# Quantised feed-forwards: means taken off on ScalarE, halves started earlier, steps reordered

## The chip, the cores and the metric

The kernel runs on one core of one Trainium2 chip, once per run. The metric is the device time of the run in microseconds; smaller is better. The engines of the core are TensorE (PE), VectorE (DVE), ScalarE (ACT), GpSimd (POOL) and SyncE (SP, which only issues transfers here). Each engine works through its own instructions strictly in order and waits on semaphores for the others.

## The reference

Four blocks, each a gated cross-attention and a gated feed-forward on x (8 batches, 128 tokens, 128 features) with a context of 77 tokens a batch:

```python
x = x + jnp.tanh(g_xattn[0]) * _L0_xattn_ref(_layernorm(x, axis=-1), ctx_1024, ...)
x = x + jnp.tanh(g_ffn[0]) * _L0_ffn_ref(_layernorm(x, axis=-1), ...)
x = x + jnp.tanh(g_xattn[1]) * _L1_xattn_ref(_layernorm(x, axis=-1), ctx_1024, ctx_1024, ...)
x = x + jnp.tanh(g_ffn[1]) * _L1_ffn_ref(_layernorm(x, axis=-1), ...)
...
```

The second feed-forward (L1, 128 -> 512 -> 128) quantises activations per token to 8 bits and weights to -1, 0, 1:

```python
def _act_quant(x):
    scale = 127.0 / jnp.clip(jnp.max(jnp.abs(x), axis=-1, keepdims=True), 1e-05)
    xq = jnp.clip(jnp.round(x * scale), -128.0, 127.0) / scale
gate = jax.nn.silu(_bitlinear(x, w_gate))
up = _bitlinear(x, w_up)
return _bitlinear(gate * up, w_down) 
```

The third feed-forward (L2, 128 -> 352 -> 128, the same gating) rounds activations and weights to FP4 in blocks of 16:

```python
scale = jnp.maximum(jnp.max(jnp.abs(xb), axis=-1, keepdims=True) / 6.0, 1e-12)
xn = xb / scale
q = _GRID[jnp.searchsorted(_MID, jnp.abs(xn))] * jnp.sign(xn) * scale
```

## The kernel before

Everything stays in SBUF; x is X[128 tokens, 8 batches, 128 features]. The eight batches go in two halves of four (HB), so that one half can be normalised while the other is still being added. The stages l = 0 to 7 are attention and feed-forward by turns; l = 3 is the second feed-forward, l = 5 the third. Each engine has one program, written out by hand in the order of its queue; the semaphores carry counts.

A layer norm is made in three steps: VectorE takes statistics per batch (bn_stats, bn_aggr: stats_of, mean_and_variance, lines 975 to 988), POOL raises variance plus epsilon to -1/2 (rsqrt, line 546), and VectorE subtracts the mean and multiplies (normalise, line 990, four 128x128 steps a half, s_z_ready).

*Second attention and second feed-forward (l = 2, 3).* The attention runs in four units of two batches. On VectorE unit k's scores are reduced and shifted, then divide, update and stats_of_unit follow for older units (loop at line 1224). In the pass k = 4 first_half() normalises the first half for l = 3 and takes its largest value; the rest of the 8-bit quantiser (z_scale, z_inverse, z_times, z_codes, lines 1263 to 1293) comes after the attention for both halves together. TensorE then transposes the codes, ScalarE evacuates them to ZCT, and gate_up1 makes two matmuls a batch. Per batch: ScalarE's silu1, VectorE's inner1 (product) and top1 (largest value); per pair of batches five small steps (largest1, guarded1, inverse1 with two, code_scale1); ScalarE's scale1 rounds, transpose_h1 turns it on TensorE, codes1 makes bf16 codes (VectorE for batches 0 to 5, ScalarE for 6 and 7), down1 makes the down product, update1 adds it to X. POOL makes the block keys of the fourth attention (block_keys(H3, ...), line 623) during that stage.

*Third feed-forward (l = 5).* After the third attention's products, VectorE adds them (line 1452), takes statistics of both halves, normalises, and makes FP4 numbers per half: fp4_numbers has largest value of blocks of 16, scale, negated scale, inverse, product, with a wait between each. ScalarE takes absolute values (f4_abs), fp4_round rounds in two steps, POOL multiplies by the scale (fp4_times_scale), TensorE transposes, ScalarE evacuates, and the gate and up matmuls run in f32 for batches 0 to 7. inner2 is the product; each pair of batches is then quantised again in the same way, transposed (h2), and multiplied by the down weights (down2). The fillers keep_busy(n, bank) are matmuls whose result nobody reads.

*Fourth attention (l = 6).* The same attention with eight units of one batch; its first_half normalises the first half for l = 7 and takes its largest value.

The order around the change, on VectorE before (lines 1454 to 1463):

```python
normalise(5, 0)
fp4_z(0)
normalise(5, 1)
fp4_round(0, HB * P // 16)
fp4_z(1)
fp4_round(1, HB * P // 16)
for b in range(4):
    inner2(b)
fp4_inner(0)
```

## Time and profile before

| | |
|---|---|
| runs | 292.24, 289.65, 291.63 us; median 291.63 |
| profiled execution, its own time | 291.97 us |
| its span, first to last instruction | 290.2 us, granted TensorE clock 0.918 |
| busy in the span | PE 230.3 (79%), DVE 201.9 (70%), ACT 129.7 (45%), POOL 65.2 (22%) |
| transfers | 5.70 MB, mean 20 GB/s, nearly all in the first fifth |

Busy times are shares of the whole span, over stages with different limits. PE's busy time holds fillers too, and pipelined matmuls, whose ends are modelled. A row of a timeline gives the start, the length, engine, line, operation, output <- input, shape, count, and in brackets the idle time before it with the engine that ended it.

### The profile page before, as it was taken

The numbers are of one execution on the slowest core, as the hardware profiler recorded it, in microseconds if no ns is written. First come the engines' busy times: TensorE is split into PE (matmuls) and PEld (weight loads), VectorE is DVE, ScalarE is ACT, GpSimd is POOL, SyncE is SP. The second block draws the span as 40 slices with busy tenths as digits, with TensorE's granted clock in tenths as the row PEclk, the third lists the DMA queues.
The fourth block names the chain that finished last, engine by engine and source line by source line (L and its number), as shares of the span: only waits on it lengthen the run. The fifth ranks groups of instructions, "written<-read, shape, count | busy, mean of one in ns | idle before, by whom it ended". The sixth has DMA issues, their size and how long they took to land. (4 is left out here: it accounts for less than half of the span.)

```text
span 290.2 us, 4018 instructions
## 1 busy us (share of the span) xinstructions
PE 230.3 (79%) x1431; PEld 159.2 (55%) x1433; DVE 201.9 (70%) x551; ACT 129.7 (45%) x226; POOL 65.2 (22%) x88
## 2 busy tenths in 40 slices
PE   7798666687998964777996498659789999886986
PEld 3556443363687720454694287348346878762455
DVE  4774979995664668977558818996385878457682
ACT  7429755566446335561320333324345465530740
POOL 4101250064993017013103110241100001004000
PEclk9958887779999997799979599798999999999999
DMA  6463013012220000000000000000000000000002
GB/s 190 118 175 102 2 13 30 7 6 15 15 14 3 2 1 0 0 2 1 0 2 0 0 0 2 0 1 0 2 1 0 2 0 2 0 2 0 1 0 72
DMA packets 25851, 5.70 MB, mean 20 GB/s; under 512 B 17789, under 2 KB 25575, under 8 KB 25831
## 3 DMA queue, kind: packets, MB, share of 16 engines
q1 hardware_dynamic: 25830, 5.45, 9.6%
q8 instruction: 11, 0.18, 0.3%
q14 instruction: 10, 0.07, 0.1%
HBM read 4.23 MB, written 0.52 MB: 16 GB/s over the span
## 5 line engine op out<-in xcount | busy, mean ns | idle before, releaser
L550 POOL TENSOR_SCALAR veps<-meanvar 128x4 f32<-128x4 f32 x16 | 4.1, 253 | 145.2 <-DVE meanvar L978 145.2
L1561 PE MATMUL SB<-identb 128*128 128x512 bf16 x115 | 29.8, 388 | 3.5 <-DVE H L1441 2.7
L1203 DVE TENSOR_REDUCE mxu<-SB 128x8 f32<-128x616 f32 x24 | 18.1, 794 | 20.3 <-PE SB L1747 20.3
L668 ACT ACTIVATE HQ<-TB 128x512 f32<-128x512 f32 (+1 forms) x36 | 17.6, 524 | 28.2 <-PE TB L1760 27.0
L1777 PEld LDWEIGHTS OB<-VC,HQ 128*128 128x128 f32 x240 | 28.0, 193 | 1.8 <-issue 1.7
L1777 PE MATMUL OB<-VC,HQ 128*128 128x27 f32 (+2 forms) x240 | 28.1, 270 | 0.7 <-ACT HQ L668 0.7
L1561 PE MATMUL OB<-identb 128*128 128x512 bf16 x95 | 26.2, 424 | 2.2 <-POOL identb L544 2.2
L993 DVE TENSOR_SCALAR Z<-X,meanvar,rstd 128x128 f32<-128x128 f32 x64 | 17.8, 341 | 9.9 <-POOL rstd L552 9.9
L1760 PE MATMUL TB<-ident,SP 128*128 128x128 f32 x120 | 17.4, 276 | 4.1 <-ACT HQ L668 4.1
L1561 PEld LDWEIGHTS SB<-identb 128*128 128x128 bf16 x115 | 11.1, 100 | 13.1 <-DVE H L1441 2.8
L1209 DVE TENSOR_TENSOR SP<-SB,mxu 128x616 f32<-128x616 f32 x24 | 17.9, 788 | 0.0
L1561 PEld LDWEIGHTS OB<-identb 128*128 128x128 bf16 x95 | 9.6, 107 | 14.0 <-issue 5.3
L1760 PEld LDWEIGHTS TB<-ident,SP 128*128 128x128 f32 x120 | 13.4, 143 | 7.0 <-issue 6.6
L822 ACT ACTIVATE SP<-SP 128x616 f32<-128x616 f32 x24 | 16.0, 709 | 2.5 <-DVE SP L1209 2.5
L973 DVE TENSOR_REDUCE hm<-H 128x1 f32<-128x512 f32 (+1 forms) x22 | 14.9, 681 | 3.0 <-ACT H L939 2.6
L552 POOL TENSOR_TENSOR rstd<-veps,minus_half 128x4 f32<-128x4 f32 x16 | 16.6, 1038 | 1.3
L668 ACT ACTIVATE ZT<-TB 128x512 f32<-128x512 f32 x12 | 7.2, 596 | 17.4 <-PE TB L1577 17.2
L557 POOL TENSOR_TENSOR KB<-A,hmask 128x154 f32<-128x154 f32 (+1 forms) x16 | 9.3, 614 | 15.6 <-DVE H L1297 8.0
L1186 DVE RECIPROCAL rcu<-OB 128x16 f32<-128x16 f32 x12 | 3.0, 250 | 13.0 <-PE OB L1777 13.0
L901 ACT ACTIVATE HQ<-HQ 128x704 f32<-128x704 f32 (+1 forms) x6 | 4.4, 733 | 15.7 <-DVE HQ L1424 15.7
L987 DVE BATCH_NORM_STATS2 stats<-X 128x6 f32<-128x128 f32 x48 | 10.5, 281 | 1.4 <-DMA X<-in_x 1.0
L1747 PE MATMUL SB<-KB,TMP 32*128 32x154 f32 (+1 forms) x128 | 9.6, 392 | 1.8 <-DVE SP L1209 1.8
(335 smaller groups left out, 512.8 us busy)
## 6 DMA issues: line engine op xcount, KB each, us to landing
X<-in_x SPq DMA_DIRECT2D x2, 256.0 KB, 3.5
C<-in_ctx SPq DMA_DIRECT2D x1, 308.0 KB
WF<-in_L_ffn_w_gate SPq DMA_DIRECT2D x2, 128.0 KB, 3.1
WF<-in_L_ffn_w_up SPq DMA_DIRECT2D x2, 128.0 KB, 2.8
WF<-in_L_ffn_w_gate SPq DMA_DIRECT2D x1, 256.0 KB, 2.8
WF<-in_L_ffn_w_up SPq DMA_DIRECT2D x1, 256.0 KB, 3.3
WF<-in_L_ffn_w_down SPq DMA_DIRECT2D x1, 256.0 KB, 4.4
WIN<-in_L_ffn_W_in SPq DMA_DIRECT2D x1, 256.0 KB
```

The costliest lines, as they stand in the source:

```text
L552: v.tensor_tensor(rstd[:, b], veps[:, b], minus_half[:, b], ALU.pow).then_inc(s_rstd, 1)
L668: act(dst, src, ACT.Copy).then_inc(name, 1)
L822: act(part, part, ACT.Exp).then_inc(s_a_exp, 1)
L973: return v.tensor_reduce(dst, src, axis, ALU.max, apply_absolute_value=True)
L987: step(v.bn_stats(stats[:, b, :], X[:, b, :]))
L993: ts(Z[:, b, :], X[:, b, :], meanvar[:, b, 0:1], rstd[:, b:b + 1], ALU.subtract, ALU.mult).then_inc(s_z_ready, 1)
L1203: step(v.tensor_reduce(most(i), hd.piece_of_scores(SB4, i), AX.X, ALU.max))
L1209: tt(SP[:, u % 2, at:at + PIECE].rearrange("p (j h s) -> p j h s", j=rows, s=S), hd.piece_of_scores(SB4, i), most(i).unsqueeze(3).to_broad ...
L1561: mm(bank_[:, :], identb[:, :], identb[:, :].unsqueeze(1).to_broadcast([P, 4, P]), start=True, stop=True)
L1747: last = mm(SBK[j][:, i * hd.cols:(i + 1) * hd.cols], QT[q, b, :], kb[q, b, :, :].rearrange("p h s -> p (h s)"), start=True, stop=True)
L1760: last = tr(TB[(3 * n + t) % 2][:, (k - k0) * P:(k - k0 + 1) * P], SP[:, u % 2, k * P:(k + 1) * P], ident[:, :])
L1777: last = mm(OB[0][:, at:at + k], PTT[:, u % 2, i * hd.ch + c, :], vc[:, u * hd.ub + i, c, 0:k], start=(c == 0), stop=(c == hd.ch - 1), ski ...
```

## The change

On VectorE normalise(3, g) and normalise(5, g) go. ScalarE takes the mean off instead, with the sign turned, and nothing is multiplied by the inverse deviation at that place; the deviation goes into the guards of the quantisers (POOL makes its positive power as well) and into the later scale factors:

```diff
+            def rsqrt_and_guard(l, g, least, name):
+                step(v.tensor_scalar(vtiny[:, b], meanvar[:, b, 1], EPS, least * least, ALU.add, ALU.mult))
+                settle()
+                v.tensor_tensor(dtiny[:, b], vtiny[:, b], plus_half[:, b], ALU.pow).then_inc(name, 1)
+                step(v.tensor_scalar(veps[:, b], meanvar[:, b, 1], EPS, None, ALU.add))
+                settle()
+                v.tensor_tensor(rstd[:, b], veps[:, b], minus_half[:, b], ALU.pow).then_inc(s_rstd, 1)
...
-            rsqrt(3, 0)
-            rsqrt(3, 1)
+            block_keys(H3, KT3, KB3, hmask3, s_kb3, 4, range(0, 6))
+            rsqrt_and_guard(3, 0, 1e-5 / 127.0, s_f1_tiny)
+            block_keys(H3, KT3, KB3, hmask3, s_kb3, 4, range(6, B))
+            rsqrt_and_guard(3, 1, 1e-5 / 127.0, s_f1_tiny)
             eng.wait_ge(s_wf1_code, 1)
             v.memset(H2P[0][:, :, I0:384], 0.0).then_inc(s_pads, 1)
-            eng.wait_ge(s_h_ready, 8)
-            block_keys(H3, KT3, KB3, hmask3, s_kb3, 4)
```

ScalarE (less_mean takes four activations; early_f1 and weights_f2 run in the attention's pass k = 4, before and after the output evacuation):

```diff
+            def less_mean(l, g):
+                for b in range(g * HB, (g + 1) * HB):
+                    eng.wait_ge(s_ln_aggr, 2 * HB * l + b + 1)
+                    act(Z[:, b, :], X[:, b, :], ACT.Identity, scale=-1.0,
+                        bias=meanvar[:, b, 0:1]).then_inc(s_z_ready, 1)
...
-            silu1(range(0, 6))
+            z_codes_transposed(0)
+            silu1(range(0, 1))
+            less_mean(3, 1)
+            silu1(range(1, 4))
             scale1(0)
+            z_codes_transposed(1)
+            silu1(range(4, 6))
+            scale1(1)
             silu1(range(6, 8))
-            for pair in range(1, 4):
-                scale1(pair)
-            for b in (6, 7):
...
+            codes1(range(2, 4))
+            scale1(2)
+            codes1(range(4, 6))
+            scale1(3)
+            codes1(range(7, 8))
...
             act(be[:, 1, :], be[:, 0, :], ACT.Exp, accum_out=bm[:, 1:2]).then_inc(s_bt_exp, 1)
+            nc.scalar.preload_act_table(ACT.Silu)
...
-            for g in range(2):
-                f4_abs(g, HB * P // 16)
-            nc.scalar.preload_act_table(ACT.Silu)
-            for g in range(2):
-                z_transposed(5, g)
+            less_mean(5, 0)
+            f4_abs(0, HB * P // 16)
+            less_mean(5, 1)
+            z_transposed(5, 0)
+            f4_abs(1, HB * P // 16)
+            silu2(range(0, 2))
+            z_transposed(5, 1)
+            silu2(range(2, 4))
```

VectorE: first_half moves ahead of divide in both attentions; the product with the scale f4s of the third feed-forward's first half is made here, that of its second half on POOL, and the last product is made in two halves; for l = 3 it is the whole first half of the quantiser; a pair takes two small steps; the orders of both feed-forwards are new:

```diff
+                    if k == hd.units:
+                        first_half()
                     if 1 <= k <= hd.units:
                         divide(k - 1)
...
-                    if k == hd.units:
-                        early = first_half()
...
+            def first_half_f1():
+                times = z_times(0, z_inverse(0, z_scale(0, largest_z(0))))
+                z_codes(0, times)
+                factors1(0)
...
             for p in range(1, 4):
                 inner1(2 * p)
                 top1(2 * p)
                 inner1(2 * p + 1)
+                top = top1(2 * p + 1)
+                if p == 1:
+                    codes1(0)
+                guarded = guarded1(p, top)
+                code_scale1(p, guarded)
+                if p == 1:
+                    codes1(1)
             update1(0)
+            codes1(6)
             stats_of(4, 0, XR[3] + HB)
+            update1(1)
             normalise(4, 0)
-            update1(1)
             stats_of(4, 1, XR[4])
...
+            added4(0)
+            stats_of(5, 0, XR[4] + 1)
+            added4(1)
+            top_a = fp4_top(0)
+            token_stats(5, 4)
+            token_stats(5, 5)
+            spread_a = fp4_spread(0, top_a)
+            token_stats(5, 6)
+            inverse_a = fp4_inverse(0, spread_a)
+            token_stats(5, 7)
+            fp4_numbers(0, inverse_a)
+            mean_and_variance(1)
+            fp4_z_scale(0)
+            fp4_round(0, HB * P // 16)
...
+            for q in range(1, 4):
+                top = fp4_top(2 + q)
+                scale = fp4_scale(2 + q, top)
+                inverse = fp4_inverse(2 + q, scale)
+                fp4_numbers(2 + q, inverse)
+                fp4_round(2 + q - 1, NB4)
+                if q < 3:
+                    inner2(2 * q + 2)
+                    inner2(2 * q + 3)
+            added5(0)
+            fp4_round(5, NB4)
+            for i in range(2):
...
+            normalise(6, 0)
+            added5(1)
+            normalise(6, 1)
```

TensorE: the transposes of later weights and of the first half's codes go into the attention's last passes; fillers and gates are placed anew:

```diff
+            gate_up1(range(0, 2))
+            eng.wait_ge(s_x_ready, XR[3])
+            keep_busy(8, OB[1])
+            gate_up1(range(2, 4))
+            keep_busy(4, OB[1])
+            transpose_z_codes(1)
+            gate_up1(range(4, 6))
+            keep_busy(4, OB[1])
             transpose_h1(range(0, 2))
             gate_up1(range(6, 8))
             for p in range(1, 4):
                 down1(range(2 * p - 2, 2 * p))
+                if p == 1:
+                    keep_busy(4, OB[1])
+                if p == 2:
+                    eng.wait_ge(s_h_ready, 13)
+                    keep_busy(6, SBK[0])
                 transpose_h1(range(2 * p, 2 * p + 2))
...
-            keep_busy(12, OB[0])
-            for g in range(2):
-                transpose_z(5, g, 1 + g, ZQ, s_f4_done)
-                if g == 0:
-                    keep_busy(13, OB[0])
+            keep_busy(26, OB[0])
+            transpose_z(5, 0, 1, ZQ, s_f4_done)
             for b in range(B):
+                if b == 2:
+                    transpose_z(5, 1, 2, ZQ, s_f4_done)
```

## Rows read from the trace of the kernel before

**Rows 1.** Chain that ended last: start us, length us, what; its first piece.
```profile
262.24 0.03 issue
```
**Rows 2.** Stretches: us, busy PE, PEld, DVE, ACT, POOL, granted clock, DMA, GB/s.
```profile
109.00:130.00 21.00, 13.17 (x80) 7.68 (x80) 18.34 (x54) 12.35 (x19) 5.96 (x10) 0.84 0.00 1
...
182.00:201.00 19.00, 13.84 (x78) 10.69 (x79) 16.54 (x30) 5.52 (x12) 6.11 (x6) 0.82 0.00 0
```
**Rows 3.** Timeline of VectorE, end of the second attention.
```profile
96.65 0.26 DVE L1186 RECIPROCAL rcu<-OB 128x16 f32<-128x16 f32 x1 [3.34 <-PE OB L1777]
...
104.78 0.69 DVE L1273 TENSOR_TENSOR ZQ<-Z,qi 128x512 f32<-128x512 f32 x1
```
**Rows 4.** Timeline of POOL, end of the second attention and second feed-forward.
```profile
93.71 1.04 POOL L552 TENSOR_TENSOR rstd<-veps,minus_half 128x4 f32<-128x4 f32 x1
...
110.92 5.32 POOL L557 TENSOR_TENSOR KB<-A,hmask 128x308 f32<-128x308 f32 x8 [7.98 <-DVE H L1297]
```
**Rows 5.** Timeline of ScalarE, the same stretch.
```profile
94.50 0.47 ACT L827 ACTIVATE OT<-OB,bv 128x256 f32<-128x256 f32 x1 [0.70 <-PE OB L1787]
98.36 0.47 ACT L827 ACTIVATE OT<-OB,bv 128x256 f32<-128x256 f32 x1 [3.38 <-PE OB L1787]
...
108.77 1.26 ACT L860 ACTIVATE SG<-SB,gs 128x512 f32<-128x512 f32 x2 [0.54 <-PE SB L1862]
```
**Rows 6.** Timeline of TensorE, third feed-forward.
```profile
163.42 1.12 PE L1577 MATMUL TB<-ident,ZQ 128*128 128x128 f32 x4 [6.20 <-POOL ZQ L642]
...
169.20 0.60 PE L1966 MATMUL SB<-WF2T,ZT 128*128 128x256 f32 x2
...
170.48 0.62 PE L1966 MATMUL SB<-WF2T,ZT 128*128 128x256 f32 x2
```
**Rows 7.** Timeline of ScalarE, third attention and third feed-forward.
```profile
142.72 0.59 ACT L668 ACTIVATE HQ<-SB 77x512 f32<-77x512 f32 x1 [0.86 <-PE SB L1607]
...
165.28 1.28 ACT L915 ACT_TABLE_LOAD   x1
166.58 0.60 ACT L668 ACTIVATE ZT<-TB 128x512 f32<-128x512 f32 x1
```
**Rows 8.** Timeline of VectorE, third feed-forward.
```profile
154.67 0.75 DVE L1452 SCALAR_TENSOR_TENSOR X<-SB,tg,X 128x512 f32<-128x512 f32 x1 [0.54 <-PE SB L1950]
...
190.58 0.89 DVE L1424 TENSOR_TENSOR HQ<-H,f4i 128x704 f32<-128x704 f32 x1
...
194.03 1.96 DVE L1433 SCALAR_TENSOR_TENSOR HQ<-HQ,HC 128x704 f32<-128x704 f32 x1
...
206.02 1.12 DVE L993 TENSOR_SCALAR Z<-X,meanvar,rstd 128x128 f32<-128x128 f32 x4 [1.47 <-POOL rstd L552]
```
**Rows 9.** Timeline of VectorE, second feed-forward and the norm behind it.
```profile
114.93 0.67 DVE L1324 SCALAR_TENSOR_TENSOR cs<-cr,us 128x2 f32<-128x2 f32 x1
...
118.28 0.15 DVE L1324 SCALAR_TENSOR_TENSOR cs<-cr,us 128x2 f32<-128x2 f32 x1
...
126.75 1.12 DVE L1335 SCALAR_TENSOR_TENSOR X<-OB,co,X 128x128 f32<-128x128 f32 x4
...
130.66 1.11 DVE L993 TENSOR_SCALAR Z<-X,meanvar,rstd 128x128 f32<-128x128 f32 x4 [1.47 <-POOL rstd L552]
```
**Rows 10.** Groups by form on ScalarE: count | busy us, mean ns | idle before.
```profile
L668 ACT ACTIVATE OT<-OB 128x128 f32<-128x128 f32 x8 | 2.2, 271 | 3.9 <-PE OB L1787 3.9
```
**Rows 11.** Timeline of TensorE, transposes of pairs in the second feed-forward.
```profile
116.70 1.97 PE L1871 MATMUL TB<-ident,HQ 128*128 128x128 f32 x8 [1.39 <-ACT HQ L867]
...
127.12 1.04 PE L1871 MATMUL TB<-ident,HQ 128*128 128x128 f32 x8
```
**Rows 12.** Timeline of TensorE and VectorE, end of the fourth attention.
```profile
258.54 0.49 PE L1794 MATMUL OB<-W3T,OT 128*128 128x128 f32 x2 [0.37 <-ACT OT L668]
...
259.11 0.69 DVE L973 TENSOR_REDUCE pm<-Z 128x1 f32<-128x512 f32 x1
259.71 0.34 DVE L1178 SCALAR_TENSOR_TENSOR X<-OB,tg,X 128x128 f32<-128x128 f32 x1
```

More of the change, by code:

```diff
@@ L797, in _, with attention @@
                      TBb[k % 2][:, 0:HT].rearrange("p (b d) -> p b d", d=P), s_wf1t)
-            def attention(l, hd, qscale, qbias, obias, units_before):
+            def less_mean(l, g):
[3 more added lines that the diff above has]
+                        bias=meanvar[:, b, 0:1]).then_inc(s_z_ready, 1)
+            def attention(l, hd, qscale, qbias, obias, units_before, early=None, between=None):
                 for g in range(2):
@@ L822, in attention @@
                             act(part, part, ACT.Exp).then_inc(s_a_exp, 1)
+                    if k == hd.units and early is not None:
+                        early()
                     if k >= 2:
@@ L829, in attention @@
                             evac(OT[:, 0:hd.ub, :], src, s_a_ote)
+                    if k == hd.units and between is not None:
+                        between()
                     if k < hd.units:
@@ new lines, in fp4_top, with fp4_scale @@
+            def fp4_top(n):
+                at, src = fp4_blocks(n)
+                if n < 2:
+                    eng.wait_ge(s_z_ready, 10 * HB + HB * (n + 1))
+                else:
+                    eng.wait_ge(s_h_ready, 14 + 2 * (n - 2) + 2)
+                return step(absmax(f4a[:, at], src))
+            def fp4_scale(n, done):
+                at, _ = fp4_blocks(n)
+                eng.wait_ge(s_dve_step, done)
+                eng.wait_ge(s_f4_done, n - 1)
+                return step(ts(f4s[:, at], f4a[:, at], 1.0 / 6.0, 1e-12, ALU.mult, ALU.max))
@@ new lines, in per_token, with by_token, fp4_spread @@
+            def per_token(t, n):
+                return t[:, hb(n)].unsqueeze(2).to_broadcast([P, HB, P // 16])
+            def by_token(t, n):
+                return t[:, fp4_blocks(n)[0]].rearrange("p (b k) -> p b k", b=HB)
+            def fp4_spread(n, done):
+                eng.wait_ge(s_f4_tiny, n + 1)
+                eng.wait_ge(s_dve_step, done)
+                return step(stt(by_token(f4m, n), by_token(f4a, n), 1.0 / 6.0, per_token(dtiny, n),
+                                ALU.mult, ALU.max))
@@ new lines, in fp4_z_scale, with fp4_inverse, fp4_numbers @@
+            def fp4_z_scale(n):
+                eng.wait_ge(s_rstd, 10 + n + 1)
+                return step(tt(by_token(f4s, n), by_token(f4m, n), per_token(rstd, n), ALU.mult))
+            def fp4_inverse(n, done):
+                at, _ = fp4_blocks(n)
+                eng.wait_ge(s_dve_step, done)
+                return step(v.reciprocal(f4i[:, at], (f4m if n < 2 else f4s)[:, at]))
+            def fp4_numbers(n, done):
+                at, src = fp4_blocks(n)
+                nb = at.stop - at.start
+                eng.wait_ge(s_dve_step, done)
+                tt(F4N[:, at.start * 16:at.stop * 16].rearrange("p (k s) -> p k s", s=16), src,
@@ L1489, in first_half_f3 @@
                 eng.wait_ge(s_z_ready, 15 * HB)
-                return step(absmax(pm[:, 1:2], half(Z, 0), AX.XY))
+                step(absmax(pm[:, 1:2], half(Z, 0), AX.XY))
             attention(6, H3, H1.units, first_half_f3)
```

328 lines of the change are left out of this document (161 added, 167 removed).

## The prediction

> **What bounds the kernel now.** I read four views in this order: the chain that ended last, the table of stretches, the timelines engine by engine of each stretch that the change touches, and the groups by form for prices. The chain begins only at 262.24 us [rows 1], in the fourth feed-forward, which the change leaves alone apart from its entry; so it says nothing here. Before it, each stage hands its result to the next, and the timelines say what is awaited. The stretches [rows 2] show that no engine is full in the second feed-forward (109 to 130) nor in the last part of the third (182 to 201): VectorE is busiest (18.34 of 21.00 and 16.54 of 19.00 us), and TensorE is granted 0.84 and 0.82 of its clock, so it spends part of both stretches at the half level (1.2 GHz). Three places stand still. (a) At the end of the second attention VectorE waits 3.34 us for the last unit's values [rows 3], while the first half's statistics are long there; POOL had begun their power at 93.71 [rows 4], and yet the first SiLU runs at 108.77 [rows 5]. (b) In the third feed-forward TensorE waits 6.20 us for the first quantised half, at 163.42, and the first gate matmul starts at 169.20 [rows 6]; in between ScalarE loads a table and evacuates the half only at 166.58 [rows 7]. (c) After that VectorE runs the FP4 quantiser in series with TensorE and POOL, to 206.02, where the last half of the next attention's input is normalised [rows 8].
>
> Times below are places in this trace; what comes later moves with them.
>
> **End of the second attention and the first half of the second feed-forward.** normalise(3, g) disappears from VectorE (1.1 us a half, as [rows 9]). ScalarE instead takes the negated difference from the mean, four 128x128 activations a half. Such a one without a bias is 0.27 us [rows 10]; a bias column is estimated at 0.1, so 0.3 to 0.4 each, 1.2 to 1.6 a half; I take 1.2. They start when ScalarE has evacuated the last probabilities and the statistics are there (93.8), end at 95.0, and put the output evacuation of 94.50 [rows 5] off by 0.5, which TensorE covers with the values of the last unit until 96.6. VectorE now does, before the last divide: largest value 0.69, two small steps 0.35, the product 0.69 [rows 3], the codes 0.43 and four small factors 0.55, that is 2.7 with the gaps, from 95.0 to 97.8. The divide stood at 96.65 [rows 3], so the last unit is 1.2 late.
>
> POOL makes it later. The block keys of the fourth attention, eight in 5.32 us [rows 4], go into POOL's queue around the two powers, which are now two a half (1.04 each [rows 4]): the last two keys run at about 96.1 to 97.4, just when VectorE makes the product and codes. In the trace a VectorE step of 128x2 with two SBUF inputs took 0.67 us where it ran under such keys [rows 9]; the same step took 0.15 at 118.28 [rows 9], with POOL idle. The bounds are 0 (VectorE comes first) and 1.3 (it waits for both); POOL and VectorE come free within 0.1 of each other and the keys run back to back, so I take 0.9.
>
> With that d = 0.9, ScalarE's last output evacuation, 98.36 before [rows 5], is at 99.5 + d; it then evacuates three weights (1.0) and the first half's codes (0.6), so the first gate runs at 101.7 + d and the first SiLU at 102.3 + d, against 108.77: 6.5 less d.
>
> **The ring of the second feed-forward.** Most of that lead is given back, because the second half's quantising (3.4 us) now lies between the inner products on VectorE, and because order costs: codes1(0) stands ahead of the code scale of pair 1, and on ScalarE codes of pair 1 stand ahead of the scaling of pair 2, and so on, so each pair goes TensorE, ScalarE, TensorE in turn. Laid out with the durations of before: transposes of pair 0 at 111.7 + d (116.70 before [rows 11]); pair 1 at 117.9 + d, after its products (2.5), codes1(1), two gates, the first down product and four fillers; pair 2 at 121.8 + d (evacuation 1.15, scaling 1.3, six fillers); pair 3 at 124.25 + d (127.12 before [rows 11]). Seven small steps and three code evacuations leave VectorE. The tail shortens: update 0 is done early, so from codes1(6) at 125.5 there are statistics 1.3, update 1 (1.3, over POOL's power) and the normalisation 1.1; it starts at 128.2 + d, against 130.66 [rows 9], where before first update, statistics and power stood in a row from 126.75 [rows 9]. Gain 2.45 - d = **1.55**; bounds 2.45, and -1.5 where four transpose groups run at the half level (1.97 for eight against 1.04 [rows 11], 0.93 each).
>
> **Third attention.** It is unchanged, but the SiLU table load moves up, behind the small Exp. It is 1.28 us [rows 7], from 141.86 (the evacuation of the probabilities started at 142.72 after 0.86 idle [rows 7]) to 143.14, and that evacuation then starts 0.43 late; TensorE waits for it. **-0.43.** Rules speak against both moves to ScalarE. The Trainium skill (ScalarE: Activation LUTs, Rules for kernel authors) budgets about 2.7 us for a switch of table; the row shows less than half, and by the page this term would be -1.85. The same section would leave an addition on VectorE; no row has these activations, and by its slope and bias cost (What ACT_TABLE_LOAD costs) four would be 1.27 us, an estimate that takes under 0.1 a half off the sum.
>
> **Third feed-forward.** Before the last statistics of the first half ScalarE is idle: differences by 155.05, during the second added half at 154.67 [rows 8]. The largest values run at 155.45 to 156.1; two statistics, the spread step (0.2 by its size; no row has the broadcast form, bounds 0.15 and 0.7 as [rows 9]) and the inverse give numbers at 158.15; absolute value 0.63, rounding 1.4, and the product with the scale is done on VectorE (0.69) instead of on POOL: 161.0. TensorE has 26 fillers up to 160.2 and keeps its clock; transposes and evacuation (ScalarE is free, no table) give the first gate at 162.35, against 169.20: 6.85. The second half is ready at 166.2, transposed between gates, and each gate needs 1.3 us (169.20 and 170.48 [rows 6]). From here VectorE bounds: it used to wait before its inner products, and now fills that with quantising. Laid out in order: numbers of pair 1 at 169.9, pair 2 at 172.75, pair 3 at 177.8, pair 4 at 182.8 (before: L1424 started at 190.58 [rows 8]). Six negations (0.1 to 0.2 each) go; the inner product becomes three-operand, estimated 0.05 dearer, -0.3 in all. Then VectorE waits: added5(0) stands ahead of the last rounding and needs the down product behind POOL's scaling of pair 3 (1.4) and TensorE's transposes: 184.55 to 187.05. That wait costs 2.5, and would have been filled by the rounding (1.8). Update and statistics 2.1, rounding 1.8 (before one step of it took 1.96 at 194.03 [rows 8], under POOL's scaling; that collision goes), two half products 1.0: 191.9. Two transposes, evacuation and down product take 1.8, added5(1), statistics and POOL's power 3.5: the last normalisation starts at 197.25, against 206.02: 8.8, less 0.3: **8.5**; bounds 5.5 (the spread steps at their dear end, two gates at the half level, pair 4's transposes slow) and 9.5.
>
> **Fourth attention.** Its first half normalisation and largest value (1.1 and 0.69 [rows 9, 12]) move ahead of the last divide, into a wait. The last update ran at 259.71, behind the largest value, but TensorE's output product had ended at 259.03 [rows 12]. **+0.65**, carried to the end; without that cover it costs nothing more than before.
>
> **Sum.** 1.55 - 0.43 + 8.5 + 0.65 = 10.3. TensorE has idle pieces of 2 to 3 us in the new order (around the sixth gate of the third feed-forward, before its last transposes, and between pairs of the second); such gaps precede the half level at the 0.82 of [rows 2]. I allow 0.9 for it, one transpose group's 0.93 [rows 11]: 9.4. The profiled execution's own time is 291.97 us, 290.2 of them span and 1.8 around it: 282.6. It lies 0.3 above the median of 291.63, so I say **282.5**.
>
> **Rivals.** (1) *Only the third feed-forward pays.* The order of codes before scaling, POOL's keys and a lower clock use up the second's 1.55: 284 to 285.5. For it: the ring goes through three engines by turns, and its gain has the wider bounds. Against: 6.5 us of head start must be lost whole. (2) *VectorE's wait moves rather than goes.* In the third feed-forward every fp4 step, and added5(0) ahead of the rounding, become waits, and its 8.5 shrinks to 4: 287. For it: VectorE has no slack from 163 to 184; against: its work there is made of steps with rows, and less than before. (3) *Slower: TensorE at the half level.* The two stretches hold 13.17 and 13.84 us of TensorE work [rows 2]; if all ran at the half level on the path, 27 us were added, 309 in the end; it decides from a third of that (9.4). Against it: TensorE has as many fillers as before or more, and a third more at the half level than 0.84 and 0.82 already contain is far. (4) *The differences hide nothing*, because ScalarE is late at both places: then about -0.43 + 0.65 and the cheaper quantiser, 289 to 292. Against: ScalarE waits for the statistics in both.
>
> **How the numbers follow.** Forecast (279 to 284) 0.64; rival 1 0.18; rival 2 0.08; rival 3 0.05; rival 4 0.05. The likeliest gives 282.5. The range takes in rivals 1 and 2 and both upper bounds (2.5 - 0.43 + 9.5 + 0.65 = 12.2: 279.6, and another 0.6 for the scatter of runs): 279.0 to 287.5. One per cent is 2.9 us, about what can be told from no change; faster 0.92, same 0.04, slower 0.04.
>
> **What would show it.** First SiLU of the second feed-forward near 103; the divide before it near 98.7, with VectorE's product longer than 0.69 if POOL holds it; transposes of pair 3 near 125; the first gate of the third 8.4 us nearer the start; VectorE idle about 2.5 us before added5(0); granted clock above 0.82 in both stretches. The forecast is wrong if the third feed-forward, from the end of the attention's product to the last normalisation, is less than 6 us shorter, or if the second ends later than before.

## The result, and the profile after

| kernel | median us | range | ratio to the kernel before in the same runs |
|---|---|---|---|
| before | 293.95 | 289.64 to 303.4 (20 runs) | |
| after | 287.11 | 281.4 to 290.9 (20 runs) | 0.9701 [0.9649, 0.9753] |
| after, once more, in a later session | 286.0 | 283.96 to 287.75 (6 runs) | 0.9839 [0.9795, 0.9883] |

The change makes the kernel faster, by 3.0% in the first comparison and 1.6% in the second, with an interval from 1.2 to 2.05%. The ratios compare the runs within 1.5% of each kernel's fastest, in the first comparison only three of after's 20 (281.4 to 284.22); the medians of all runs give 0.977 and 0.982. So the gain is nearer to 2% than to 3%. The forecast was 9.4 us of 291.97, or 3.2%, with 282.5 us against 291.63. On the first comparison 0.9701 of 291.63 is 282.9, on the second 0.9839 of it is 286.9. The trace of after is of its longest execution (290.9 us, span 289.1), so a second trace of it (span 282.2) stands beside the first.

Cut at the same events of the timelines, the traces look as follows. m is the start of the last unit's maxima in the second attention; SiLU is the first SiLU of the second feed-forward, counted from m; FF2 goes from m to the normalisation for the third attention; A3 from there to the first added half; FF3 from there to the last normalisation for the fourth attention; A4 from there to the normalisation behind it. Each stage has its length in us and, behind a stroke, its mean granted clock. The rest behind A4 is 27.9 to 28.0 us in every kernel. Each row is one execution. m itself lies between 80.65 and 84.82, as stretches at TensorE's half level (pieces, below) fall differently ahead of it: the same code up to m took 84.11 us at a mean clock of 0.86 in before and 80.65 at 0.89 in third_only.

| trace | SiLU | FF2 | A3 | FF3 | A4 | span |
|---|---|---|---|---|---|---|
| before | 24.66 | 46.55 / 0.93 | 21.40 / 0.92 | 53.96 / 0.87 | 56.24 / 1.00 | 290.2 |
| after | 19.57 | 47.51 / 0.89 | 19.85 / 1.00 | 47.41 / 0.93 | 61.61 / 0.86 | 289.1 |
| after, second trace | 19.56 | 47.37 / 0.89 | 19.86 / 1.00 | 47.39 / 0.93 | 57.11 / 0.94 | 282.2 |
| third_only | 25.69 | 47.71 / 0.89 | 21.86 / 0.92 | 47.41 / 0.93 | 61.69 / 0.86 | 287.2 |
| second_only | 19.14 | 45.78 / 0.96 | 19.41 / 1.00 | 53.75 / 0.87 | 55.62 / 1.00 | 285.6 |
| table_later | 20.09 | 46.54 / 0.89 | 19.40 / 1.00 | 47.41 / 0.93 | 59.91 / 0.89 | 282.4 |
| ring | 19.14 | 43.32 / 0.95 | 24.33 / 0.80 | 46.51 / 0.96 | 56.79 / 0.97 | 281.0 |
| fill_gates | 19.57 | 44.53 / 0.96 | 19.86 / 1.00 | 46.42 / 1.00 | 66.02 / 0.79 | 288.2 |
| add_last | 20.23 | 45.19 / 0.92 | 19.86 / 1.00 | 46.06 / 0.93 | 58.37 / 0.91 | 278.7 |
| fill_att | 19.56 | 47.36 / 0.89 | 19.85 / 1.00 | 47.41 / 0.93 | 55.62 / 1.00 | 282.1 |
| fill_att_again | 19.57 | 44.54 / 0.96 | 19.85 / 1.00 | 47.42 / 0.93 | 57.22 / 0.94 | 280.4 |
| late8 | 20.22 | 45.19 / 0.92 | 19.86 / 1.00 | 47.41 / 0.93 | 58.78 / 0.94 | 280.7 |
| best1 | 19.14 | 43.31 / 1.00 | 21.03 / 0.92 | 45.74 / 1.00 | 56.87 / 0.97 | 278.3 |
| best2 | 18.44 | 42.62 / 1.00 | 21.02 / 0.92 | 45.39 / 0.96 | 55.93 / 0.97 | 274.8 |

Read the first three rows. FF3 pays 6.6 us, and at least 6.5 in every trace that has its new code. A3 is 1.5 shorter, because before had a piece at the half level there. FF2, which was to give 1.55, takes 0.8 to 1.0 more. And A4, which the change touches at one place only, takes 0.9 to 5.4 us more. From m to the end of A4 the two traces of after are thus 1.8 and 6.4 us shorter than before. Of the 8.0 us by which the second trace's span is shorter, 1.6 lie ahead of m and so come from where the half-level pieces fell in that execution. The clock says which stages: here are stretches of after, in the columns of [rows 2] (us, busy PE, PEld, DVE, ACT, POOL, granted clock, DMA share, GB/s).

```profile
105.00:131.00 26.00, 20.50 (x109) 11.31 (x108) 18.29 (x52) 14.99 (x27) 1.79 (x5) 0.85 0.00 1
...
174.00:181.50 7.50, 6.46 (x22) 5.50 (x22) 6.43 (x11) 1.47 (x3) 2.78 (x2) 0.54 0.00 0
...
199.60:225.50 25.90, 22.47 (x166) 14.91 (x166) 16.56 (x30) 11.70 (x22) 0.00 (x0) 1.00 0.01 2
225.50:229.00 3.50, 3.50 (x20) 2.53 (x19) 1.61 (x5) 1.94 (x4) 0.00 (x0) 0.52 0.00 0
229.00:245.50 16.50, 15.02 (x135) 12.81 (x127) 12.16 (x28) 9.48 (x21) 1.27 (x2) 1.00 0.01 1
245.50:260.00 14.50, 14.13 (x61) 11.56 (x61) 5.11 (x19) 3.98 (x8) 0.19 (x1) 0.53 0.01 1
```

In the fourth attention (the last four lines) two stretches of 3.5 and 14.5 us run at the half level (1.2 GHz), although TensorE was busy for 22.47 of the 25.90 us ahead of the first and 15.02 of the 16.50 ahead of the second, with no single wait over 0.94 us in the first of the two. third_only, whose fourth attention is that of before, has its low pieces at the same two places:

```profile
222.60:227.00 4.40, 4.40 (x28) 3.45 (x27) 2.54 (x7) 1.91 (x4) 0.00 (x0) 0.61 0.00 0
243.00:259.32 16.32, 15.95 (x72) 12.67 (x72) 5.02 (x20) 4.59 (x9) 1.26 (x2) 0.58 0.01 1
```

The second trace of after, the same kernel, has two shorter ones at other places, 46 and 53 us behind its last norm at 197.13, where the first had them 26 and 46 behind:

```profile
197.13:243.00 45.87, 40.61 (x321) 30.24 (x320) 30.34 (x62) 23.07 (x46) 1.26 (x2) 1.00 0.01 1
243.00:246.50 3.50, 3.50 (x17) 2.39 (x17) 2.81 (x9) 1.56 (x3) 0.00 (x0) 0.60 0.00 0
246.50:250.00 3.50, 3.39 (x26) 2.88 (x24) 0.79 (x3) 0.28 (x1) 0.00 (x0) 0.91 0.00 0
250.00:254.24 4.24, 3.70 (x13) 2.27 (x14) 1.34 (x9) 2.16 (x3) 1.26 (x2) 0.60 0.02 4
```

So the pieces change from one execution of a kernel to the next. The execution of before that was traced did the same work at the full level (2.4 GHz) throughout:

```profile
206.00:262.00 56.00, 49.57 (x378) 36.53 (x378) 35.16 (x81) 26.98 (x53) 2.30 (x4) 1.00 0.01 1
```

VectorE's timeline of after answers [rows 3, 8, 9] (start, length, instruction, in brackets the idle time before it and what ended it):

```profile
97.28 1.06 DVE L1320 TENSOR_TENSOR ZQ<-Z,qi 128x512 f32<-128x512 f32 x1
98.38 0.81 DVE L1324 TENSOR_SCALAR HC<-ZQ 128x512 bf16<-128x512 f32 x1
...
99.60 0.22 DVE L1235 RECIPROCAL rcu<-OB 128x16 f32<-128x16 f32 x1
...
115.65 0.69 DVE L1368 TENSOR_SCALAR HC<-TB 128x512 bf16<-128x512 f32 x1 [2.58 <-PE TB L1988]
...
181.00 0.53 DVE L1515 SCALAR_TENSOR_TENSOR H<-SB,SG 128x352 f32<-128x352 f32 x1 [0.90 <-ACT SG L953]
...
188.56 0.75 DVE L1527 SCALAR_TENSOR_TENSOR X<-OB,tg,X 128x512 f32<-128x512 f32 x1 [2.78 <-PE OB L2100]
...
193.27 1.12 DVE L1042 TENSOR_SCALAR Z<-X,meanvar,rstd 128x128 f32<-128x128 f32 x4
196.05 0.75 DVE L1527 SCALAR_TENSOR_TENSOR X<-OB,tg,X 128x512 f32<-128x512 f32 x1 [1.66 <-PE OB L2100]
...
199.59 1.12 DVE L1042 TENSOR_SCALAR Z<-X,meanvar,rstd 128x128 f32<-128x128 f32 x4 [1.47 <-POOL rstd L560]
```

The old 3.34 us in front of the divide [rows 3] are used. A new wait stands at 115.65 (for the transposes of the first code pair), and the two for down products, 0.61 and 0.30 us before, are 2.78 and 1.66 (188.56 and 196.05). The two first lines are long because of POOL (answers [rows 4]):

```profile
97.09 1.81 POOL L576 TENSOR_TENSOR KB<-A,hmask 128x308 f32<-128x308 f32 x2
```

ScalarE (answers [rows 5, 7]): the four differences take 1.26 us, the first SiLU runs at 104.39, and the table load (143.18) now stands in front of the evacuation of the probabilities.

```profile
94.78 1.26 ACT L822 ACTIVATE Z<-X,meanvar 128x128 f32<-128x128 f32 x4
...
104.39 0.69 ACT L894 ACTIVATE SG<-SB,gs 128x512 f32<-128x512 f32 x1 [1.25 <-PE SB L1970]
...
143.18 1.28 ACT L934 ACT_TABLE_LOAD   x1
144.47 0.59 ACT L687 ACTIVATE HQ<-SB 77x512 f32<-77x512 f32 x1
```

TensorE (answers [rows 6, 11]): eight transposes at 1.87, 1.50 and 1.27 us, the first gate of the third feed-forward at 162.06, and the seventh at the half level (1.22 for what took 0.70) after 3.08 us of idleness.

```profile
114.55 1.87 PE L1988 MATMUL TB<-ident,HQ 128*128 128x128 f32 x8
...
122.12 1.50 PE L1988 MATMUL TB<-ident,HQ 128*128 128x128 f32 x8
...
128.27 1.27 PE L1988 MATMUL TB<-ident,HQ 128*128 128x128 f32 x8 [0.21 <-ACT HQ L901]
...
162.06 0.70 PE L2091 MATMUL SB<-WF2T,ZT 128*128 128x256 f32 x2 [0.69 <-ACT ZT L687]
...
175.03 1.22 PE L2091 MATMUL SB<-WF2T,ZT 128*128 128x256 f32 x2 [3.08 <-DVE H L1515]
...
193.33 0.83 PE L2100 MATMUL OB<-WD2T,A 128*128 128x128 f32 x6
...
194.33 1.68 PE L2100 MATMUL OB<-WD2T,A 128*128 128x128 f32 x12
```

### The profile page after: what moved, and what is told of

Its sections match the earlier page's. It is cut to its first block and busy times, and to the rows that moved or that the text cites. A ratio compares the mean times of both kernels' runs of the same rounds, so it can differ in the third digit from the quotient of the medians.

```text
span 289.1 us, 4045 instructions
## 1 busy us (share of the span) xinstructions
PE 239.6 (83%) x1436; PEld 165.4 (57%) x1436; DVE 197.1 (68%) x528; ACT 135.9 (47%) x245; POOL 70.8 (25%) x96
## 3 DMA queue, kind: packets, MB, share of 16 engines
q1 hardware_dynamic: 25830, 5.45, 9.6%
## 5 line engine op out<-in xcount | busy, mean ns | idle before, releaser
L1878 PEld LDWEIGHTS OB<-VC,HQ 128*128 128x128 f32 x240 | 30.6, 208 | 2.0 <-issue 2.0
L1662 PE MATMUL SB<-identb 128*128 128x512 bf16 x112 | 30.7, 410 | 0.9 <-ACT H L988 0.9
L1878 PE MATMUL OB<-VC,HQ 128*128 128x27 f32 (+2 forms) x240 | 30.6, 283 | 0.8 <-ACT HQ L687 0.8
L1662 PE MATMUL OB<-identb 128*128 128x512 bf16 x101 | 28.3, 428 | 2.2 <-POOL identb L552 2.2
L1861 PE MATMUL TB<-ident,SP 128*128 128x128 f32 x120 | 19.5, 301 | 3.4 <-ACT HQ L687 3.4
L1861 PEld LDWEIGHTS TB<-ident,SP 128*128 128x128 f32 x120 | 15.3, 157 | 6.5 <-issue 6.1
L1042 DVE TENSOR_SCALAR Z<-X,meanvar,rstd 128x128 f32<-128x128 f32 x48 | 13.4, 341 | 5.8 <-POOL rstd L560 5.8
L560 POOL TENSOR_TENSOR rstd<-veps,minus_half 128x4 f32<-128x4 f32 x12 | 13.1, 1090 | 1.0
L1036 DVE BATCH_NORM_STATS2 stats<-X 128x6 f32<-128x128 f32 x44 | 9.6, 280 | 1.4 <-DMA X<-in_x 1.1
L1678 PE MATMUL TB<-ident,Z 128*128 128x128 f32 x40 | 6.7, 294 | 3.8 <-DVE Z L1042 3.7
```

Of the source, the lines that this page charges most:

```text
L560: v.tensor_tensor(rstd[:, b], veps[:, b], minus_half[:, b], ALU.pow).then_inc(s_rstd, 1)
L1042: ts(Z[:, b, :], X[:, b, :], meanvar[:, b, 0:1], rstd[:, b:b + 1], ALU.subtract, ALU.mult).then_inc(s_z_ready, 1)
L1662: mm(bank_[:, :], identb[:, :], identb[:, :].unsqueeze(1).to_broadcast([P, 4, P]), start=True, stop=True)
L1861: last = tr(TB[(3 * n + t) % 2][:, (k - k0) * P:(k - k0 + 1) * P], SP[:, u % 2, k * P:(k + 1) * P], ident[:, :])
L1878: last = mm(OB[0][:, at:at + k], PTT[:, u % 2, i * hd.ch + c, :], vc[:, u * hd.ub + i, c, 0:k], start=(c == 0), stop=(c == hd.ch - 1), ski ...
```

## The experiments

**Each half of the change alone, and after once more.** third_only is before with the change of the third feed-forward and of the table load ahead of it; second_only is before with the rest, the earlier first half of the fourth attention included. In after_again nothing is changed. The core of third_only's edit (second_only is after with these lines turned round):

```diff
-            rsqrt(5, 0)
-            rsqrt(5, 1)
+            rsqrt_and_guard(5, 0, 1e-12, s_f4_tiny)
...
-            nc.scalar.preload_act_table(ACT.Silu)
-            for g in range(2):
-                z_transposed(5, g)
-            silu2(range(0, 6))
+            less_mean(5, 0)
+            f4_abs(0, HB * P // 16)
+            less_mean(5, 1)
+            z_transposed(5, 0)
```

> The changed kernel once more, for a second profile. Lengths between markers on VectorE, before to after so far: from the first maximum of the second attention's last unit to the normalisation of the third attention's first half 46.55 to 47.51; from there to the first added half of the third feed-forward 21.40 to 19.85; from there to the last normalisation before the fourth attention 53.96 to 47.41; from there to the last normalisation before the fourth feed-forward 56.24 to 61.61; rest 27.94 to 27.9. Theory A (the loss of 5.4 in the fourth attention is TensorE's half level in that one execution, not its order): 55.5 to 56 where the granted clock there is 1.00, the total then near 281 to 284. Theory B (the new order of the fourth attention costs it): 60 or more again, at full clock too.

> Only the third feed-forward is changed; the second, and the place of the first half in both attentions, are as before. Theory A (the third feed-forward carries the gain): ratio 0.970 to 0.980, its stretch 53.96 to 45.5 to 47.5, nothing else shorter. Theory B (the second carries half): ratio 0.985 or more.

> Only the second feed-forward is changed, and the place of the first half in both attentions; the third feed-forward is as before. Theory A: the stretch from the second attention's last unit to the third attention's first normalised half stays within 1 us of 46.55, and the ratio is 0.995 to 1.005, of it 0.65 us from the fourth attention. Theory B (the prediction's 1.55): the stretch is 45.0 or less and the ratio 0.988 to 0.994.

Measured against before: third_only 0.9934 [0.9900, 0.9968], second_only 0.9921 [0.9887, 0.9955]. Together the halves make 1.45%, after's 1.6% of the same session within the noise. In third_only the stretch came as its theory A said and the ratio as theory B did; in second_only the stretch (45.78) is theory A's and the ratio theory B's; after_again's A4 (57.11 at 0.94) lies between its two. The traces say more than the totals: the new FF3 is worth 6.55 us in third_only as in after (47.41), but A4 pays most of it back (61.69, clock 0.86, against 56.24), in a kernel whose fourth attention is that of before. So the low clock in A4 needs no edit there, and the moved first half doesn't bring it by itself: second_only has 55.62 at the full level with it. All eight traces with the new FF3 and no fillers inside A4 have low pieces there, neither of the two with the old FF3 has. That links A4's clock to the work ahead, but it rests on one execution each of before and second_only. The second feed-forward shows how far one execution differs from another: third_only has before's code there, and took 47.71 at 0.89 for 46.55 at 0.93. Each half by itself is worth 0.7 to 0.8%.

**table_later.** The load of the Silu table goes behind the differences of the third feed-forward.

```diff
             act(be[:, 1, :], be[:, 0, :], ACT.Exp, accum_out=bm[:, 1:2]).then_inc(s_bt_exp, 1)
-            nc.scalar.preload_act_table(ACT.Silu)
...
             less_mean(5, 1)
+            nc.scalar.preload_act_table(ACT.Silu)
             z_transposed(5, 0)
```

> The SiLU table of the third feed-forward is loaded after the second less_mean there instead of behind the small Exp of the third attention. The prediction's term: 0.43 us shorter than the changed kernel between the normalisation of the third attention's first half and the first added half, and the first gate of the third feed-forward no later after that, since ScalarE stands idle for 1.77 us there. Rival (TensorE covers the load, its wait comes from elsewhere): the same length, 19.85 at full clock.

A3 fell from 19.85 to 19.40 us and FF3 stayed at 47.41, so the load costs 0.45 where after has it and nothing where ScalarE waits for the quantiser. The evacuation comes 1.26 us behind the small Exp (138.15 in that trace) and not 1.71:

```profile
139.41 0.59 ACT L687 ACTIVATE HQ<-SB 77x512 f32<-77x512 f32 x1 [0.86 <-PE SB L1708]
```

third_only, which has the load at after's place and before's clock of 0.92, needs 0.46 more there than before. Whole: 0.9757 [0.9712, 0.9803] beside 0.9839 [0.9795, 0.9883] for after in the same session. That is some 2.4 us, but the two intervals touch, and by the means of all six runs of each (284.8 and 285.9) it is 1.1. The trace accounts for 0.45; the rest isn't explained by this edit. With four to ten runs each, none of the single edits to after (this one, ring, fill_gates, add_last, fill_att, late8) is told from after by its total alone: their intervals overlap after's. What is read below is read from stages.

**ring.** The first two code evacuations on VectorE go behind the code scale of the third pair.

```diff
                 top = top1(2 * p + 1)
-                if p == 1:
-                    codes1(0)
                 guarded = guarded1(p, top)
                 code_scale1(p, guarded)
-                if p == 1:
+                if p == 2:
+                    codes1(0)
                     codes1(1)
```

> After with one change of order on VectorE in the second feed-forward: the evacuations of the first two code pairs no longer stand ahead of the inner products of the third pair. In the changed kernel VectorE stood 2.58 us before the first of them. If that order is what gives the head start back, the stretch from the last unit's maxima to the next norm falls from 47.4 to 45.5 to 46.5 us and the first three pairs' transposes come 1 to 2 us earlier. If the half clock of the stretch is what gives it back, it stays at 47.0 to 47.7 with three pieces of low clock as before.

```profile
113.30 1.27 DVE L1368 TENSOR_SCALAR HC<-TB 128x512 bf16<-128x512 f32 x2
```

The wait is gone (no bracket), and FF2 takes 43.32 us, under both ranges of the expectation. Not all of the 4.2 us to after is order: fill_gates and fill_att_again have after's own code in this stage and needed 44.53 and 44.54, because only one early piece of it ran at the half level. The wait in front of the first code pair is 1.28 us in fill_gates. Between these kernels and ring lie 1.2 us, of which 0.43 stand ahead of the first SiLU, where the order is the same. Order is thus worth 0.8 to 1.2 us at a clock of 0.95 to 0.96, and the half level the other 3.0. In this execution A3 gave the gain back (24.33 at 0.80). Whole: 0.9783 [0.9688, 0.9878].

**fill_gates.** Ten fillers where TensorE waits in front of the seventh gate product of the third feed-forward.

```diff
+                if b == 6:
+                    keep_busy(10, OB[0])
                 if b >= 2:
                     eng.wait_ge(s_h_ready, 14 + b - 1)
```

> After with ten fillers (about 2.2 us) in the 3.08 us for which TensorE waits ahead of the seventh gate product of the third feed-forward. If that gap is what the half clock of the two last gates follows, they take 1.3 us each and not 2.6, and the stretch from the second added half to the last norm falls from 47.4 to 46.0 to 46.7 us. If VectorE sets the pace there, the gates run at the full clock and the stretch stays at 47.2 to 47.6. What the fourth attention does then (57 to 62 us, or 55.5 to 56.5) tells whether its low clock hangs on the work ahead of it.

```profile
105.00:129.00 24.00, 18.03 (x114) 9.64 (x111) 19.14 (x59) 14.05 (x22) 1.66 (x4) 1.00 0.00 1
194.21:260.00 65.79, 60.85 (x375) 46.29 (x375) 35.71 (x81) 27.40 (x53) 2.34 (x4) 0.79 0.00 1
```

```profile
170.64 0.70 PE L2093 MATMUL SB<-WF2T,ZT 128*128 128x256 f32 x2 [0.92 <-DVE H L1515]
...
175.19 0.95 DVE L1515 SCALAR_TENSOR_TENSOR H<-SB,SG 128x352 f32<-128x352 f32 x2
```

The gates run at the full level (0.70, not 1.22), VectorE's 0.90 us wait for the last of them is gone, and FF3 falls by 0.99. But A4 took 66.02, the longest of all, with the clock at 0.79: whole 0.9880 [0.9832, 0.9928]. In this execution the low clock was mended in one place and came in another; whether the fillers brought it there isn't shown.

**add_last.** added5(0) goes behind the last rounding and the last half products.

```diff
-            added5(0)
             fp4_round(5, NB4)
...
+            added5(0)
             normalise(6, 0)
             added5(1)
```

> After with the addition of the first half's down product moved behind the last rounding and the last two half products on VectorE. It stood ahead of them and waited 2.78 us. If VectorE's wait was on the path, the stretch falls from 47.4 to 45.4 to 46.4 us; if the way through POOL's scaling and TensorE sets the end there, it stays at 47.0 to 47.6.

```profile
180.80 1.96 DVE L1511 SCALAR_TENSOR_TENSOR HQ<-HQ,HC 128x704 f32<-128x704 f32 x1
182.79 0.96 DVE L1577 TENSOR_TENSOR SG<-HQ,f4s 128x352 f32<-128x352 f32 x2
183.66 0.74 DVE L1527 SCALAR_TENSOR_TENSOR X<-OB,tg,X 128x512 f32<-128x512 f32 x1
```

VectorE doesn't wait ahead of this addition any more, and FF3 falls from 47.41 to 46.06. It is 1.35 and not the 1.8 of the rounding, because the rounding now runs beside POOL's scaling again and its second step takes 1.96 us as in [rows 8], not 0.89. Whole: 0.9837 [0.9706, 0.9968].

**fill_att, twice.** Fillers in the fourth attention: three narrow ones in each unit, ahead of the second group of transposes, and three wide ones in the gap of the last.

```diff
+                        if l == 6 and t == 1:
+                            for _ in range(3):
+                                mm(TB[(3 * n + t) % 2][:, 0:P], identb[:, :], identb[:, :], start=True, stop=True)
...
+                    if l == 6 and k == hd.units - 1:
+                        eng.wait_ge(s_a_sub, 2 * (units_before + hd.units))
+                        keep_busy(3, SBK[0])
```

> After with three 128-column filler products in each unit of the fourth attention, ahead of the second group of transposes, and three 512-column ones where TensorE waits for the last unit. If the half clock in the fourth attention comes from TensorE's own small products and gaps there, it stays at 1.00 and the stretch from the last norm to the next is 55.5 to 56.5 us, against 57.1 to 62.2 with the new third feed-forward, and the whole is 1 to 5 us shorter. If it has another cause, the low pieces stay and the stretch is 57 to 62 us.

> The kernel of fill_att once more, for a second trace and more times. If its fillers are what kept the fourth attention at the full clock, the stretch is again 55.5 to 56.9 us; if that was the luck of one execution, it lies at 57 to 62 us, where the kernels without the fillers lay.

The two traces, in that order:

```profile
195.00:252.00 57.00, 51.93 (x408) 38.52 (x407) 36.58 (x85) 27.64 (x54) 2.53 (x4) 1.00 0.01 1
```

```profile
195.00:252.00 57.00, 52.78 (x399) 39.54 (x398) 35.27 (x81) 27.61 (x53) 2.32 (x5) 0.94 0.01 1
```

The first time the full level held and A4 took 55.62 us; the second time it didn't (57.22). With these fillers A4 is 55.62, 57.22, 56.87 and 55.93 (best1, best2 have them too); without them, behind the new third feed-forward, it is 61.61, 57.11, 61.69, 59.91, 56.79, 66.02 and 58.37 (the expectation counted third_only's as 62.2). So they seem to help, but the two groups overlap, and they don't remove the low clock. Whole: 0.9778 [0.9737, 0.9819] and 0.9749 [0.9643, 0.9854].

**late8.** The work of the fourth attention is that of after, but eight more fillers stand in front of it.

```diff
-                keep_busy(8, SBK[1])
+                keep_busy(16 if l == 6 else 8, SBK[1])
```

> After with eight more 512-column fillers (about 1.8 us) ahead of the first transposes of the fourth attention, whose own work is unchanged. If the half clock inside the attention hangs on where its products come in time and not on what they are, its low pieces go or move to other units, and the stretch from the last norm of the third feed-forward is 56.5 to 58.5 us, 1 to 1.8 of it the fillers. If the products and gaps of the attention alone decide, the low pieces stand about 26 and 46 us behind the norm as in after, and the stretch is 59 to 64 us.

```profile
194.00:208.00 14.00, 11.29 (x69) 5.45 (x67) 7.26 (x13) 6.38 (x11) 0.00 (x0) 1.00 0.00 1
208.00:214.00 6.00, 6.00 (x39) 4.33 (x38) 3.04 (x6) 2.78 (x5) 0.00 (x0) 0.72 0.00 0
214.00:226.00 12.00, 11.31 (x105) 9.45 (x97) 9.22 (x18) 5.97 (x13) 0.00 (x0) 1.00 0.00 1
226.00:231.00 5.00, 5.00 (x33) 3.82 (x32) 2.68 (x8) 2.49 (x5) 0.00 (x0) 0.66 0.00 0
231.00:252.70 21.70, 19.57 (x152) 15.90 (x152) 13.04 (x39) 10.05 (x21) 2.52 (x4) 1.00 0.01 2
```

The last norm starts at 193.97 here. The low pieces lie 14 to 20 and 32 to 37 us behind it, and from there to the end the clock is full, where after had its longest low piece (45.9 us behind its norm). A4 took 58.78 us, between the two ranges. The same products in the same order met the half level at other places. That the shift did it isn't shown: without any shift the pieces stand 26 and 46 us behind the norm in after, 46 and 53 in its second trace. Whole: 0.9784 [0.9688, 0.9879].

**best1 and best2.** All of the above but late8, with more fillers in the waits of the second and third feed-forward; best2 moves POOL's last two keys behind the second half's powers as well.

```diff
-            block_keys(H3, KT3, KB3, hmask3, s_kb3, 4, range(6, B))
             rsqrt_and_guard(3, 1, 1e-5 / 127.0, s_f1_tiny)
+            eng.wait_ge(s_h_ready, 13)
+            block_keys(H3, KT3, KB3, hmask3, s_kb3, 4, range(6, B))
```

> After with the single changes together: the Silu table's load behind the differences, the order of ring, the order of add_last, the fillers of fill_att and fill_gates, and fillers in TensorE's waits of the second feed-forward (seven ahead of the last unit's transposes, four and four around the gate products of the second half) and five more in the third. If the low clock follows gaps and small products that can be filled, the clock is 1.00 from the end of the second attention to 290 except in the third attention, the stretches are 43 to 44.5 (second feed-forward), 19.4 (third attention), 45.0 to 46.2 (third feed-forward) and 55.5 to 56.2 us (fourth attention), and the whole is 273 to 277 us. If the chip lowers the clock elsewhere when one place is filled, one of these stretches is 2 to 6 us longer and the whole is 279 to 284.

> best1 with the last two block keys of POOL behind the second half's powers and the inner product of the sixth batch, so that they don't run while VectorE makes the first half's product and codes. If POOL's keys are what lengthens these two steps (1.06 and 0.81 us in after), they take 0.69 and 0.43 us, and the first SiLU comes 0.5 to 0.8 us earlier (19.5 falls to 18.8 from the last unit's maxima). If VectorE's steps are that long by themselves, nothing moves there. Either way the whole is within 1 us of best1, as the last unit's products can take the lead back.

```profile
94.36 0.69 DVE L1321 TENSOR_TENSOR ZQ<-Z,qi 128x512 f32<-128x512 f32 x1
95.08 0.43 DVE L1325 TENSOR_SCALAR HC<-ZQ 128x512 bf16<-128x512 f32 x1
```

That is best2: the two steps have their own lengths again (1.05 and 0.82 in best1), and the SiLU comes 0.70 us earlier. Both kernels beat before: 278.99 us, 0.9601 [0.9508, 0.9693], and 277.76 us, 0.9560 [0.9497, 0.9622], in four runs each. best2's interval lies under both of after's, best1's overlaps the lower of them. FF2 is at the full level and takes 43.31 and 42.62. A3, where no filler was added, has a half-level piece instead (21.03 at 0.92), and A4 keeps one (0.97). So best1's whole lies between its two ranges.

## Why the prediction was right, and where it wasn't

The sign was right, and so was the largest term. That the total lies in the range is in part luck: from m to the end of A4, where the terms lie, the traces give 1.8 and 6.4 us for the forecast 9.4, and by the prediction's own sign ("or if the second ends later than before") its second feed-forward, counted from m, failed in both traces of after. The terms, one by one:

- **Head start of the second feed-forward: right.** The prediction moved the first SiLU by 6.5 - 0.9 = 5.6, so to 19.06 behind m. It measured 19.14 where no half-level piece lay ahead of it (second_only, ring, best1) and 19.57 in after. The wait d behind POOL's keys was put at 0.9 and measured 0.70 (best1 less best2). Its mechanism is shown by the move of the keys: 1.05 and 0.82 us with them, 0.69 and 0.43 without. The Trainium skill (SBUF — State Buffer, Who interferes with whom) says that a VectorE instruction with two SBUF inputs contends with a GpSimd instruction that reads SBUF, and that the second to issue is blocked until the first has finished. The trace agrees in that the product, which has two SBUF inputs, took 0.37 us longer; the codes step, with one, took 0.38 longer.
- **The ring, +1.55: the layout was right, the clock in it wrong.** The prediction's layout ends FF2 after 46.55 - 1.55 = 45.0. With one early low piece the same code took 44.53 and 44.54. In after two more pieces lie at 112.5 to 123.5, and it took 47.51: -0.96, inside the lower bound of -1.5, which was set by transposes at the half level. In the nine traces with after's code here FF2 takes 44.53 to 47.51, 46.0 in the mean: which of them a run gets is the clock's doing, and the forecast had one value for it. That codes1(0) ahead of the code scale costs something was named; the price is 0.8 to 1.2 us (ring).
- **Third attention, -0.43: right**, 0.45 (table_later). The Trainium skill's budget (ScalarE: Activation LUTs, Rules for kernel authors) of about 2.7 us for a switch doesn't fit: the row has 1.28, of which ScalarE's 0.86 us wait hides most, and the next activation starts right behind it. A3 is 1.5 us shorter in after because the clock (0.92 to 1.00) gives 2.0, as second_only has it without the load (19.41), and the load takes 0.45.
- **Third feed-forward, +8.5: measured 6.55.** The start was right (first gate predicted at 162.35, measured at 162.06; added half at 152.06 and 152.18), and the wait before added5(0) was foreseen (2.5; 2.78). Two terms were mis-sized. First, the two last gates at the half level were in the lower bound but not in the value: 0.99 (fill_gates gives it back). Second, the way from the last half products to added5(1) was put at 1.8, with one down product; three stand there (193.33 and 194.33, 0.83 and 1.68 long) and it took 196.05 - 193.27 = 2.78: 1.0 more. Together 2.0. Part of the 6.55 is the clock's (0.87 before, 0.93 after); how much was not taken apart.
- **Fourth attention, +0.65: right at the full level** (56.24 to 55.62 in second_only and fill_att: 0.62), **and swamped by what the prediction had at nothing.** The low clock cost after 6.0 us there (61.61 against 55.62), its second trace 1.5, and table_later, whose fourth attention is the same, 4.3. That ordinary executions pay so much is shown by third_only (61.69 in one of 289.06 us, its median 289.05).
- **The clock allowance, -0.9: the step that failed.** It was sought in the two stages that were changed, and the price of one transpose group was taken. It fell upon FF2 (about 3 in after) and on the nearly unchanged A4 (1.5 to 6.0). Rival 3 had the mechanism; of the two stages that it named, the second feed-forward paid, and the fourth attention it did not name. Its sum was never reached. What hid the miss is that before paid for the same thing in other places: A3 (0.92), where after pays nothing, and FF3 (0.87), where after has less (0.93).
- **The other rivals.** Rival 1 (only the third pays) came true in both traces of after: the head start of 5.1 us at the first SiLU is lost whole by the end of FF2. Of the causes that it named, the lower clock cost 3.0 us and the order 0.8 to 1.2; POOL's keys cost 0.7 ahead of the SiLU. It isn't the rule: with one early low piece the same code keeps 2.0 (44.53), and second_only keeps 0.8 (45.78) and 0.8% of the whole. Rival 2's waits are there at 188.56 and 196.05 (2.78 and 1.66 us); against the forecast FF3 is short by 2 us and not by 4.5. Rival 4 (the differences hide nothing) is out: with them the first SiLU comes 5.1 us earlier and FF3 is 6.55 us shorter.

**What stays open.** Which stretch of the same TensorE work is granted the half level. Shown: A4 can have long low pieces with none of its own code changed (third_only), its code can also run at 1.00 throughout (before and second_only), and the pieces differ between executions of one kernel (after and its second trace, fill_att and its second). Likely, but resting on few traces: that the new third feed-forward ahead brings them, and that fillers inside make them fewer. Not shown: that a shift moves them, and what the chip goes by. How before's fourth attention fares in its other executions (289.64 to 303.4 us) wasn't traced.

## What to carry to other kernels

Split the time of both kernels into stages at common events and set the granted clock beside each length, before believing a total, and take more than one trace of each: in third_only 6.55 us were won in one stage, and 5.45 lost in one that nobody edited. Half-level pieces can come in stages that a change leaves alone; a forecast's range must hold them there too, not in the changed stages alone. With fillers in TensorE's waits, an order in which no consumer stands in front of the step that feeds the next pair, the table's load in a wait, and POOL's two-input work kept out of VectorE's two-input steps, the kernel is 4.4% under before, where the change alone is 1.6 to 3.0% under it; the share of each was not taken apart.

## What the runs showed of the hardware

- TensorE was granted the half level right after a stretch at the full one in which it was busy for 22.47 of 25.90 us with no wait over 0.94 us; the same products ran at 1.00 in before. The same code of the fourth attention took 56.24 us at a mean clock of 1.00 (before) and 61.69 at 0.86 (third_only).
- Two executions of one kernel were granted the half level at different places: 26 and 46 us behind the last norm in after, 46 and 53 in its second trace.
- A VectorE step with a single SBUF input, fp32 to bf16, was held by POOL too: 0.81 us against 0.43 (128x512). POOL's two keys took 1.81 us beside these steps and 1.37 in best2, away from them.
- An ACTIVATE of 128x128 fp32 with a bias column and a scale took 0.39 us by itself and 1.26 for four back to back, which overlap; a copy of the same shape without a bias took 0.27 [rows 10].
